# A decoder layer in fp32: two residual sums moved into the weights of cross attention and feed-forward

### What does this kernel compute?

```python
x = _layernorm(x + attn(x, w_qkv, w_o))        # 16 heads of 128, window of 64, rotary
x = _layernorm(x + xattn(x, ctx, Wq, bq, Wk, bk))
x = _layernorm(x + ffn(x, weight, gate_w, A_w, B_w))

def xattn(x, c, Wq, bq, Wk, bk):
    query, key = c @ Wq.T + bq, c @ Wk.T + bk
    attention = softmax(query @ key.T)          # (b, m, n), 256 x 256
    return einsum('bln,bmn->blm', x, attention)

def ffn(x, weight, gate_w, A_w, B_w):
    out = x @ weight.T
    cw = two largest of softmax(x @ gate_w.T), normalised, the other experts 0
    t = einsum('bsh,erh->bser', x, A_w) * cw[..., None]
    return out + 16.0 * einsum('bser,eor->bso', t, B_w)
```

### What does the change do?

The identity table becomes 128 x 384, an identity between two blocks of zeros (three times the bytes). When VectorE normalises the cross-attention matrix it adds a window of that table to it, by one scalar-tensor-tensor instruction in place of a tensor-scalar one (eight in all). GpSimd adds the identity to the diagonal blocks of the feed-forward weights once, in slot 3. `add_residual` on TensorE (eight calls) and `add_dense` on GpSimd (two) are gone; VectorE copies B0 and B1 behind cross attention where it added, and adds the feed-forward product where it added the residual with it.

```diff
-        ident = sb("ident", [P, P])
+        ident_pad = sb("ident_pad", [P, 3 * P])
+        ident = ident_pad[:, P:2 * P]
...
-            def add_residual(part, bank, stop):
-                return pe.matmul(bank[:, 0:DM], ident[:, :], acc[:, part[0], :], start=False, stop=stop)
...
-                                       mix_T[:, i // 2, k, :], start=(k == 0),
-                                       stop=(k == KT - 1 and not residual_in_bank(1, part)))
-                if residual_in_bank(1, part):
-                    mm = add_residual(part, bank_xm[i], True)
+                                       mix_T[:, i // 2, k, :], start=(k == 0), stop=(k == KT - 1))
...
                 if part == B0:
-                    pe.wait_ge(ffn_in, 48)
+                    pe.wait_ge(own_added, 2)
...
                               start=(k == 0), stop=False)
-                add_residual(part, bank_f[part[0]], False)
...
                 for m in range(2):
-                    last = dve.tensor_scalar(energy[:, b, m, :], energy[:, b, m, :], xinv[:, b, m:m + 1],
-                                             None, ALU.mult)
+                    own = ident_pad[:, (1 - m) * P:(3 - m) * P]
+                    last = dve.scalar_tensor_tensor(energy[:, b, m, :], energy[:, b, m, :], xinv[:, b, m:m + 1],
+                                                    own, ALU.mult, ALU.add)
...
-                dve.tensor_tensor(rows(part), bank_xm[i][:, 0:n * DM].rearrange("p (m n) -> p m n", m=n),
-                                  rows(part), ALU.add).then_inc(x2_summed, n)
+                dve.tensor_copy(rows(part), bank_xm[i][:, 0:n * DM].rearrange("p (m n) -> p m n", m=n)
+                                ).then_inc(x2_summed, n)
...
-                dve.wait_ge(base_done, end(part))
                 dve.wait_ge(f_ready, end(part))
                 dve.tensor_tensor(rows(part), bank_f[i][:, 0:n * DM].rearrange("p (m n) -> p m n", m=n),
-                                  rows(part), ALU.add).then_inc(x3_summed, n)
+                                  ff(part)[:, :, 0:DM], ALU.add).then_inc(x3_summed, n)
...
-                if last(it, slot, 2):
-                    add_dense(B0)
+                if first(it) and slot == 3:
+                    add_own()
...
-            def add_dense(part):
-
-                pool.wait_ge(ff_copied, end(part))
-                pool.tensor_tensor(rows(part), rows(part), ff(part)[:, :, 0:DM],
-                                   ALU.add).then_inc(base_done, part[1])
+            def add_own():
+
+                pool.wait_ge(ffn_in, 48)
+                pool.wait_ge(tab_in, 64)
+                for k in range(KT):
+                    own = ffn_w[:, k, k * P:(k + 1) * P]
+                    pool.tensor_tensor(own, own, ident[:, :], ALU.add).then_inc(own_added, 1)
...
-            add_dense(B1)
...
-        "identity": np.eye(P, dtype=f32),
+        "identity": np.pad(np.eye(P, dtype=f32), ((0, 0), (P, P))),
```

More of the change, by code:

```diff
@@ L205, in build @@
         shift_done, x3_done_act = sem("shift_done"), sem("x3_done_act")
-        ff_ready, ff_copied, base_done, lmax_done, lexp_done, gate_step, lora_done = (
-            sem(n) for n in ("ff_ready", "ff_copied", "base_done", "lmax_done", "lexp_done", "gate_step",
+        ff_ready, ff_copied, own_added, lmax_done, lexp_done, gate_step, lora_done = (
+            sem(n) for n in ("ff_ready", "ff_copied", "own_added", "lmax_done", "lexp_done", "gate_step",
                              "lora_done"))
@@ L305, in _ @@
             sp.dma_start(mask[:, :], score_mask).then_inc(tab_in, 16)
-            sp.dma_start(ident[:, :], identity).then_inc(tab_in, 16)
+            sp.dma_start(ident_pad[:, :], identity).then_inc(tab_in, 16)
             load(WO, 0, 0)
```

### Where does the old version spend its time?

One profiled execution on the slowest core, in us unless ns is written; L12 is line 12 of the kernel. 1 busy time (PEld: TensorE's weight loads), 2 busy tenths in 40 slices (PEclk: granted clock), 3 DMA queues, 4 the chain that ended last, 5 costly groups with the idle time before them and its releaser, 6 DMA issues.

```text
span 339.2 us, 7039 instructions
## 1 busy us (share of the span) xinstructions
PE 320.8 (95%) x2048; PEld 287.2 (85%) x2048; DVE 292.0 (86%) x923; ACT 161.1 (47%) x496; POOL 164.5 (49%) x157
## 2 busy tenths in 40 slices
PE   5799799999999999999999999999999999999894
PEld 2579698999999999999999999999998878987772
DVE  0699999899989998999999989998999999978784
ACT  2486554555555555544444444444444335442351
POOL 0647756566656665654444444444446333413433
PEclk9999989999999999999999999999999999999999
DMA  6905202122211121011010110001101000000002
GB/s 209 407 23 154 81 13 64 62 65 63 62 62 62 62 62 62 31 34 31 31 34 31 33 34 32 31 31 31 31 31 33 0 3 0 1 33 3 0 14 79
DMA packets 9926, 17.98 MB, mean 53 GB/s; under 512 B 1200, under 2 KB 2224, under 8 KB 9776
## 3 DMA queue, kind: packets, MB, share of 16 engines
q1 hardware_dynamic: 9904, 17.71, 15.9%
HBM read 16.66 MB, written 1.05 MB: 52 GB/s over the span
## 4 chain that ended last, share of the span: by engine, by line
DVE 57%; issue 20%; ACT 10%; PE 6%; POOL 2%; DMA 2%; DVEq 1%; ACTq 1%; SPq 1%; POOLq 0%
DVE rope L671 12%; DVE rope L669 11%; DVE rope L670 7%; DVE head_lo L694 6%; ACT probs L929 5%; ACT probs L931 5%; DVE masked L679 3%; DMA stage<-w_qk_dram 2%; DVE stats L769 2%; DVE probs L689 2%; DVE acc L701 2%; DVE rinv L686 2%; DVE acc L779 2%; POOL rstd L1127 1%; DVE probs L688 1%
## 5 line engine op out<-in xcount | busy, mean ns | idle before, releaser
L1085 POOL TENSOR_TENSOR qk_lo<-stage,qk_hi 128x512 fp32r<-128x512 f32 x32 | 41.9, 1311 | 68.5 <-ACT qk_hi L911 68.5
L1092 POOL TENSOR_TENSOR qr<-rope 128x512 f32<-128x512 f32 x32 | 40.7, 1272 | 46.1 <-DVE rope L671 46.1
L929 ACT ACTIVATE probs<-masked,nmin 128x128 f32<-128x128 f32 x64 | 25.3, 395 | 69.2 <-DVE nmin L679 69.2
L1092 POOL TENSOR_TENSOR kr<-rope 128x512 f32<-128x512 f32 x32 | 41.3, 1292 | 25.5 <-DVE rope L671 25.5
L938 ACT ACTIVATE vals<-bank_vy 128x512 f32<-128x512 f32 x32 | 19.1, 596 | 55.0 <-PE bank_vy L344 54.7
L344 PE MATMUL bank_vy<-v_hi,x_hi 128*128 (+1 forms) x128 | 36.8, 288 | 0.8 <-DVE acc L701 0.7
L344 PE MATMUL bank_vy<-o_hi,head_hi 128*128 (+1 forms) x122 | 36.9, 302 | 0.0
L344 PE MATMUL bank_vy<-v_hi,x_lo 128*128 (+1 forms) x128 | 36.2, 282 | 0.0
L344 PE MATMUL bank_vy<-v_lo,x_hi 128*128 (+1 forms) x128 | 36.1, 282 | 0.0
L679 DVE CUSTOM_DVE_ANT_0 masked<-bank_s,mask 128x128 f32<-128x128 f32 (+1 forms) x128 | 34.1, 319 | 2.2 <-issue 1.0
L344 PE MATMUL bank_vy<-o_hi,head_lo 128*128 (+1 forms) x122 | 34.4, 282 | 0.0
(11 more groups left out here) (175 smaller groups left out, 967.2 us busy)
## 6 DMA issues: line engine op xcount, KB each, us to landing
stage<-w_qk_dram SPq DMA_DIRECT2D x32, 256.0 KB, 2.7
stage<-w_v_dram SPq DMA_DIRECT2D x8, 256.0 KB, 3.0
stage<-w_o_dram SPq DMA_DIRECT2D x8, 256.0 KB, 2.8
acc<-x_nat_dram SPq DMA_DIRECT2D x1, 1024.0 KB, 7.7
kr<-ctx_T_dram SPq DMA_DIRECT2D x2, 256.0 KB, 3.3
rope<-x_T_dram SPq DMA_DIRECT2D x1, 512.0 KB, 6.3
energy<-x_T_dram SPq DMA_DIRECT2D x1, 512.0 KB, 5.0
out_dram<-acc SPq DMA_DIRECT2D x2, 256.0 KB, 2.5
```

The source lines that it names most:

```text
L929: act.activation(probs[:, b, 0:S0], masked[:, b, 0:S0], ACT.Exp, bias=nmin[:, b, 0:1], scale=-1.0, accum_out=rsum[:, b, 0:1])
L1085: pool.tensor_tensor(weight_part(piece, it, slot, 1), staged(piece), weight_part(piece, it, slot, 0).bitcast(F32), ALU.subtract).then_inc( ...
L1092: pool.tensor_tensor(dst[:, slot % 2, :], rope[:, n, :], rope[:, n + 1, :], ALU.add).then_inc(rotated, 1)
```

### How long did it take before?

| what | us |
| --- | --- |
| time, median of three | 341.1 |
| the profiled execution: its own time | 341.19 |
| its span in the trace | 339.2 |
| busy over the span: TensorE, VectorE, ScalarE, GpSimd | 320.8, 292.0, 161.1, 164.5 |
| 15 to 45 us (30 us): TensorE, VectorE, GpSimd busy | 27.36, 28.18, 18.89 |
| 45 to 290 us (245 us): TensorE, VectorE, GpSimd busy | 242.61, 222.63, 124.37 |
| 290 to 312 us (22 us): TensorE, VectorE, GpSimd busy | 21.34, 18.46, 6.23 |
| 312 to 320 us (8 us): TensorE, VectorE, GpSimd busy | 7.58, 5.98, 3.67 |
| 320 to 330 us (10 us): TensorE, VectorE, GpSimd busy | 8.69, 8.49, 3.92 |
| GpSimd's two residual sums (L1140) | from 282.18, 1.28 long; from 314.55, 1.27 long |
| VectorE, L826, the mean of those from 290 us on | 0.215 |
| VectorE, L779 from SBUF, median over the span | 0.408 |
| VectorE, first normalisation of the probabilities in slot 3 (L686 to L689) | from 47.32 |
| VectorE, sums L855 and L801 from PSUM, 512 columns | 0.68 to 0.69 |

### What was predicted before the run?

VectorE was taken to bound the first slots, and a chain of waits through VectorE and GpSimd the end, with TensorE slack. -0.9 - 0.5 - 0.1 + 1.0 + 0.2 = -0.3 us gave 340.8 us, range 339.6 to 342.0.

### What happened to the run time?

Change in run time: +0.38%.

| | median, us | range, us | runs |
| --- | --- | --- | --- |
| before | 341.07 | 339.99 to 342.68 | 8 |
| after | 342.48 | 342.01 to 342.62 | 8 |

The ratio after to before is 1.0038, with a 95% interval of 1.0019 to 1.0056: slower by 0.6 to 1.9 us. The change was forecast to end at 340.8 us, with 342.0 as the upper end of the range.

What follows compares the result with a forecast made beforehand.

Steps and rivals of the forecast that it cites:

- Eight wider instructions on VectorE: First slots, bound by VectorE: eight scalar-tensor-tensor instructions over 256 columns add 1.1 us, of which 1.0 us was counted.
- The same instructions under GpSimd's work: Cross-attention normalisation in the first slot: the prediction counted no overlap with GpSimd's sums there.
- in a shifted slot: Unnamed slot: a new overlap of GpSimd and VectorE takes the slow case from 341.7 to 342 us; no separate chance given.
- GpSimd's residual sum beside the gating of slot 30: At 282.46 us: its removal frees a VectorE instruction of 0.9 us; -0.5 us counted, TensorE being busy from 290 us on.
- GpSimd's residual sum behind the last slot: L1140, from 314.55 us: the chain passes through the VectorE instruction beside it, so removal gives 0.9 us back.
- The identity matmuls: Eight calls on TensorE, some 0.43 us each, mostly beside the path: nothing counted for their removal.
- A copy in place of a sum from PSUM: VectorE copies where it had summed from PSUM: 0.1 us gained.
- GpSimd's two new sums in slot 3: At about 47 us, beside VectorE's normalisation from 47.32 on, which they may hold up: +0.2 us counted.
- The larger identity table: Start of the kernel: the table should land before anything waits for it; nothing counted.

### Why was the prediction wrong?

The time came out at 342.48 us where 340.8 was forecast, 0.5 us above the range. The main cause is a collision in the first slot, which the prediction had at other places but not there. The new normalisation of the cross-attention matrix is longer, so its last two instructions slid under two GpSimd sums, and VectorE needed 2.70 us for the pair in place of 0.88. With GpSimd made to wait until VectorE was done, and nothing else changed, the kernel took 340.45 us, 2.0 us less.

Term by term, the prediction's size first:

- Eight wider instructions on VectorE, +1.0 us: measured +1.06 us, the step of slot 0 with GpSimd held back being 10.61 us and that of before 9.55. This was right, and so was the claim that VectorE sets the pace there and the delay passes to the end: the slots from 1 to 29 took 253.69 us before and 253.70 after.
- The same instructions under GpSimd's work: not in the sum. This is the step that failed. It cost 1.82 us. The prediction added the longer instructions as if the rest stood still, and it looked for a new overlap only in slot 3 and, as 0.3 us at the upper end of the range, "in a shifted slot" that it did not name. The trace of before held what was needed: the last tensor-scalar pair began at 22.45 us and ended at 23.07, GpSimd's two sums ran from 22.76 to 25.46 and were released by ScalarE, hence would not move with VectorE. With the three pairs ahead of it 0.27 us longer each, the last one would begin near 23.3 and be caught. Two runs confirm it from both sides: the new form alone, put into the kernel before, gave 343.7 us, and the plain form, put back into the kernel after (which then leaves that identity out), gave 339.48.
- GpSimd's residual sum beside the gating of slot 30, -0.5 us: measured -0.67. The instruction beside it fell from 1.09 to 0.21 us, but VectorE then waited 0.31 us for ScalarE's exponentials, where the gap had been 0.11. The prediction expected TensorE to take its part; the size was near, the reason wrong.
- GpSimd's residual sum behind the last slot, -0.9 us: measured -0.93. With both sums put back into the kernel after, writing to an unused tile, it took 344.18 us, 1.7 us more.
- The identity matmuls, 0: measured 0. Behind the start of the last slot the kernel without them, but with the sums, took 48.57 us, and the kernel before 48.59.
- A copy in place of a sum from PSUM, -0.1 us: measured 0. The copy and the sum both took 0.69 us.
- GpSimd's two new sums in slot 3, +0.2 us: they held one VectorE instruction for 0.2 us (0.49 in place of 0.29 at 50.02 us), but the slot took 7.88 us in both kernels. Measured 0.
- The larger identity table, 0: no trace shows a delay by it.

The measured terms are +1.06 + 1.82 - 0.67 - 0.93 = +1.28 us, the medians differ by 1.41. Without the collision the same terms give -0.5 us, and the run with GpSimd held back confirms that, at a ratio of 0.9986 (0.9973 to 0.9999).

What the held instructions have in common can be read from the traces. Held were a scalar-tensor-tensor form with two tensors in SBUF, a tensor-tensor form with both in SBUF (L826, 1.09 us), and tensor-scalar forms from SBUF to SBUF (L779, 1.35 us; that of the probabilities at 36.30 us before, 1.99 us, beside a GpSimd sum of 2.39). Not held were rotations that read one operand from PSUM: the six from 22.98 us before took 0.68 to 0.69 us each with GpSimd at work beside them. GpSimd is held too when it comes second: its first sum began at 22.76 us before, beside a VectorE instruction on the matrix that had started 0.04 us ahead, and took 1.45 us; in the kernel after with GpSimd made to wait for VectorE it took 1.29. The Trainium skill, "SBUF — State Buffer", section "Who interferes with whom", states this as a rule: a VectorE instruction with two SBUF inputs contends with a GpSimd instruction that reads SBUF, tensor-scalar can contend in a 2-port mode, and the one that issues second waits for the whole of the other. The traces agree in all of these cases, the pair with its 2.70 us in place of 0.88 among them; whether a tensor-scalar form ran in a 2-port mode no trace shows. By that rule the old and the new form could both have been held; what differed is when they ran.

### What carries over to other kernels?

When an instruction gets longer, lay it and all behind it on that engine over the timeline of the engines that don't move with it; a collision can cost more than the length (here 1.82 us for 1.06). VectorE and GpSimd over SBUF at the same time is the pair to look for, in both directions: two GpSimd sums off the chain of waits cost 1.6 us through VectorE, while sixteen matmuls that had gone from a TensorE busy for 95% of the span were worth nothing. Where such a collision is found, an ordering wait on the engine with slack can be worth more than the change that caused it: here 2.0 us for a change that had cost 1.4.

The largest collision of this kernel was there before and is there after. In slot 2 the normalisation of the probabilities falls beside three GpSimd sums. From VectorE's timeline before:

```profile
36.30 1.99 DVE L688 TENSOR_SCALAR probs<-probs,rinv 128x128 f32<-128x128 f32 x1
38.21 1.33 DVE L689 TENSOR_SCALAR probs<-probs,rinv 128x192 f32<-128x192 f32 x1
39.65 1.10 DVE L688 TENSOR_SCALAR probs<-probs,rinv 128x128 f32<-128x128 f32 x1
```

In slot 3 the same instructions take 0.29, 0.31 and 0.29 us, and slot 2 takes 11.23 us where slot 3 takes 7.88. How much of the difference an ordering wait would give back was not tried.

### What did the runs show of the hardware that was not expected?

The held pair starved TensorE, whose clock then fell. TensorE waited 2.16 us for the pair's result (timeline of TensorE after):

```profile
25.58 1.12 PE L519 MATMUL bank_t<-ident_pad,energy 128*128 128x128 f32 x4 [2.16 <-DVE energy L708]
```

Stretches of the kernel after: length, busy time of TensorE, its weight loads, VectorE, ScalarE and GpSimd, granted clock, share of the DMA engines, GB/s.

```profile
20.00:24.00 4.00, 2.43 (x15) 1.32 (x13) 3.89 (x10) 4.00 (x13) 1.66 (x2) 1.00 0.00 0
24.00:28.00 4.00, 2.42 (x12) 2.42 (x13) 3.94 (x6) 0.84 (x2) 1.63 (x2) 0.61 0.00 0
28.00:32.00 4.00, 4.00 (x24) 3.61 (x24) 3.38 (x16) 2.29 (x10) 2.19 (x2) 0.96 0.86 253
```

The same of the kernel after with GpSimd's two residual sums put back, in which the first slot is that of the kernel after:

```profile
21.00:25.00 4.00, 1.57 (x11) 0.86 (x9) 3.93 (x8) 2.98 (x8) 2.91 (x2) 0.90 0.00 0
25.00:29.00 4.00, 3.66 (x17) 3.67 (x18) 3.92 (x7) 0.60 (x1) 1.28 (x1) 0.50 0.24 60
29.00:31.00 2.00, 2.00 (x10) 2.00 (x9) 0.98 (x6) 0.87 (x2) 1.27 (x1) 0.50 0.93 276
```

In the first the granted clock was back at 0.96, near its upper level (2.4 GHz), from 28 us on, and slot 1 took 7.28 us, where the kernel before has 7.29. In the second it stayed at 0.50, the lower level of 1.2 GHz, until the scores of slot 0 were done; the matmuls of 256 columns took 0.41 us where they take 0.28, VectorE had to wait for the scores, and slot 1 took 8.19 us. So a hold-up of one engine can be paid twice, the second time not in every execution: the extra 0.9 us shows in one of the three traces with the held pair. How often it falls in unprofiled runs was not measured.

The kernel before has such a stretch too, but elsewhere. In slot 0 TensorE stayed busy and the clock high (first line); while the probabilities of slot 2 were held, TensorE was busy for 1.61 of 4 us, and then the clock was low (the other two):

```profile
20.00:24.00 4.00, 3.75 (x24) 2.54 (x24) 3.84 (x15) 4.00 (x14) 1.24 (x1) 1.00 0.00 0
38.00:42.00 4.00, 1.61 (x12) 1.28 (x12) 3.96 (x7) 1.71 (x4) 2.66 (x3) 1.00 0.22 72
42.00:46.00 4.00, 4.00 (x17) 3.87 (x17) 3.88 (x10) 0.06 (x1) 1.48 (x2) 0.57 0.18 59
```

The kernel after had the clock at 1.00 from 38 to 46 us, and slots 2 and 3 took as long as before to within 0.04 us. A low clock there cost nothing that shows.
